# Three edits put into one kernel of a language-model tower: four accumulators ahead of the gelu, query maxima over half of the keys, 31 instead of 32 tiles of routed experts

## The chip, the core and the metric

One core of a Trainium2 chip runs the whole kernel as one launch. The metric is device time in microseconds, the median of several executions. All times below are of that kind, or times inside one profiled execution. TensorE is written PE, VectorE DVE, ScalarE ACT, GpSimd POOL and the queue that issues most of the transfers SP.

## What is computed

The tower takes 2 x 1024 token ids and gives 2 x 1024 x 256 numbers. Five parts follow each other:

```python
x = emb[tokens] + pos_emb[:T]
for l in range(4):                                  # the trunk
    x = x + ssm(layernorm(x), ...)                  # state scan, C, D
    h = gelu(layernorm(x) @ w1[l] + b1[l])          # 256 -> 1024
    x = x + h @ w2[l] + b2[l]                       # 1024 -> 256
h = layernorm(x)
h = h + attention(h)         # 16 heads of 16, rotary, softmax over 1024 keys
h = h + routed(h)            # 16 experts 256 -> 512 -> 256, each token takes its best 2
h = h + retention(h)
h = h + gated(h)             # 8 experts 256 -> 1024 -> 256, all tokens
```

Matrix products in the trunk and the experts are made from float16 parts: a product is hi x hi + hi x lo + lo x hi, three matmuls.

## The kernel before

`tower` calls `trunk`, `rotary_attention`, `routed_experts`, `retention` and `gated_experts`, each a block with its own semaphores and a barrier at its end. Within a block every engine has its program written out by hand; the order of the work is the order in the code, and semaphores alone join the engines.

**Trunk.** The tokens stand in four groups of 512. Two layers make one round of a hardware loop, so a round has K = 8 steps (and a ninth half one), and there are two rounds. Step k works on two things: the feed-forward part of group k-1 and the state part of group k. PE's order in a step is: four `hidden` blocks (f = 0 to 3, six matmuls each), `u`, four more `hidden` blocks, `y_state`, `y_ff` for three of four token tiles, two `turn`s, the last `y_ff`. In the last step of a round there is no `u` and no `y_state`. A `hidden` block writes `pH[:, f % 2, :]`, so from f = 2 on it waits until the gelu of f-2 has read it. ACT makes for each f the gelu (`hf`, a ring of three) and its float16 part `hhi`; DVE makes the rest `hlo` (L370). Between f = 3 and f = 4 DVE does the scan (L385), ACT `hst_hi` (L322) and DVE `hst_lo` (L387). Behind the last `hlo` DVE adds `y_state`'s result to X (L376), which frees `pY` for `y_ff`. `y_ff` waits at its first token tile for all eight `hlo`. `pT[1]`, two banks, holds the turned input of the feed-forward part and is idle from the affine of the step before to the `turn` in this step.

**Attention.** Heads go in four quads of four. The softmax needs the maximum of each query's scores first: a maximum unit (`max_scores`, L1217) is one query tile and one head, two matmuls of 64 rows for the two halves of the keys, into one of two slots of two banks (`pairs`); DVE reduces the 1024 scores to one number in `qa` (`query_max`, L993). There are 32 units a quad. When a quad's are done, PE turns `qa` into `qT`, one `turn_q` per pair of heads (L1228), and ACT copies it (`turned_q`, L901). The scores proper (`scores`, L1244) come two to a step into three banks, the two of a step on different halves of PE's rows; ACT takes the exp (L896); every second step PE adds four of them times the values (`values`, L1255, eight records). Maximum units, turns, outputs (`turn_out`), projections and the next batch's input share the two slots, in the order that `take` hands out; `wait_slot` waits for the reader of the use before last. `LEAD = MU + AHEAD` maximum units stand before the first score, then one goes with each step; the turns of quad d stand at the steps that `turn_steps` gives. From step `FIRST = MAXES - LEAD` on the next batch's projections and norms are worked in, one part every three steps, and after them, from `EARLY` on, the next batch's first maxima.

**Routed experts.** Each token's two picks are sorted by expert into tiles of 256 (`SLOTS`), `NS` of them; a table `eid` gives each tile's expert. Step by step PE does a tile's up products, the turn of the next tile's rows and the down product of the tile before. The steps are: tile 0, a hardware loop of two tiles a round, and the last tile, written out. SP loads 1.5 MB of weights per tile.

Of the kernel before, what the change touches and what calls it, by code (L numbers as in the profile page):

```python
# [26 lines left out]
P = 128  # L27
# [54 lines left out]
def trunk(nc, a, X, ident):  # L82
# [19 lines left out]
    with ExitStack() as ctx:  # L102
# [31 lines left out]
        pU = pT[0][0:S, 0, :]  # L134

# [134 lines left out]
        def _(act):  # L270
# [190 lines left out]
        def _(pe):  # L461
# [17 lines left out]
            def hidden(i, k, f):  # L479
                lj = k // NG  # L480
                if f >= 2:
                    pe.wait_ge(gelu_done, seen(i, k, FT, f - 1))
                for c in range(KD):
                    x_hi, x_lo = xhi[:, 1, c, :], xlo[:, 1, c, :]
                    pe.matmul(pH[:, f % 2, :], w1v(whi[lj], c, f), x_hi, start=(c == 0), stop=False)  # L485
                    pe.matmul(pH[:, f % 2, :], w1v(whi[lj], c, f), x_lo, start=False, stop=False)
                    ins = pe.matmul(pH[:, f % 2, :], w1v(wlo[lj], c, f), x_hi, start=False, stop=(c == KD - 1))
                ins.then_inc(h_done, 1)
# [24 lines left out]
            def y_ff(i, k, t):  # L513
                lj = k // NG
                tok = slice(t * P, (t + 1) * P)
                if t == 0:
                    pe.wait_ge(hlo_done, seen(i, k, FT, FT))
# [4 lines left out]
                for f in range(FT):  # L522
                    ins = three(pY[:, t, :], hhi[:, f, tok], hlo[:, f, tok], w2v(whi[lj], f), w2v(wlo[lj], f), False, f == FT - 1)
# [42 lines left out]
def rotary_attention(nc, a, X, ident, ident16):  # L566
# [24 lines left out]
    AHEAD = 5  # L591
# [35 lines left out]
    def turn_steps(d):  # L627

        return (QSTEPS * d - AHEAD + 1, QSTEPS * d - AHEAD + 2)

# [15 lines left out]
    def main_uses(i, st):  # L646
# [3 lines left out]
        for d in range(1, QUADS):  # L650
            for j in range(2):
                if st == turn_steps(d)[j]:
                    yield "turn", i, 2 * d + j
# [9 lines left out]
    def lead_uses(i):  # L663
# [4 lines left out]
        yield "turn", i, 1  # L668
# [28 lines left out]
    with ExitStack() as ctx:  # L697
# [38 lines left out]
        ob = s.sb("ob", [P, 2, GN])  # L736
        orec = s.sb("orec", [P, 2, GT, FOUR])
# [12 lines left out]
                 "hdev_done lo_done turn2 kT_done qT_done m_done mx_done mturn mq_done sT_done ka_set qa_set exp_done av_done out_copied o_turned "  # L750
# [6 lines left out]
        def seen(i, each, n):  # L757

            return i * each + n
# [24 lines left out]
        def wait_slot(eng, *use):  # L784
# [14 lines left out]
            elif kind == "turn":  # L799
                eng.wait_ge(m["mq_done"], seen(i, PAIRS, k + 1))  # L800
# [32 lines left out]
        def _(pool):  # L833
# [32 lines left out]
            pool.wait_ge(m["mturn"], seen(0, PAIRS, PAIRS))  # L866
# [10 lines left out]
        def _(act):  # L877
# [20 lines left out]
            def turned_q(i, p):  # L898

                act.wait_ge(m["mturn"], seen(i, PAIRS, p + 1))  # L900
# [1836 lines left out]
```

## Time and profile before

| | |
|---|---|
| median of 3 executions | 2753.6 us (2752.56 to 2756.48) |
| the profiled execution | 2747.78 us, its span 2745.9 us |
| PE busy in the span | 2150.7 us (78%) |
| DVE, ACT busy | 1585.1 us (58%), 1326.4 us (48%) |
| mean granted clock | 0.887 |
| trunk | about 64 to 627 us |
| attention | about 628 to 1262 us |
| routed experts | about 1262 to 1665 us |
| retention, gated experts | 1665 to 2008, 2008 to 2746 us |

The span runs from the first to the last instruction. Busy time of PE includes the pipelined tails of matmuls, so a busy PE can still have a free place at the start of the next one. A granted clock of 1.00 is 2.4 GHz, 0.50 is 1.2 GHz; a mean between them says for what share of a stretch each level held. "Idle before" is the time for which an engine had nothing to do ahead of an instruction, and behind the arrow stands what ended it.

### The profile page before, as it was taken

What the parts mean: (1) busy time and instruction counts of PE and PEld (TensorE: products, weight loads), DVE (VectorE), ACT (ScalarE), POOL (GpSimd) and SP (SyncE); (2) the same over time, 40 slices, a digit from 0 to 9 for tenths busy, and PEclk for the clock granted to TensorE, in tenths of its full rate; (3) what the DMA queues carried; (4) which work ended last, traced back from release to release, by engine and by line L of the source; (5) the groups of instructions that cost most, each with busy time, mean ns of one, the idle gap of its engine ahead of it and who ended that gap; (6) DMA issues with size and microseconds to landing.
All of it is one profiled execution on the core that took longest, in us unless ns stands there. A gap on an engine that the chain in (4) does not pass through costs nothing. (4 is left out here: it accounts for less than half of the span.)

```text
span 2745.9 us, 40794 instructions
## 1 busy us (share of the span) xinstructions
PE 2150.7 (78%) x15450; PEld 1325.4 (48%) x15450; DVE 1585.1 (58%) x2691; ACT 1326.4 (48%) x2252; POOL 363.4 (13%) x399
## 2 busy tenths in 40 slices
PE   1888878893688888884799944555379999999998
PEld 1666546662212231222688832443246656566665
DVE  3555456557887768735777746877453333333332
ACT  1545445451456734772566723544144444444453
POOL 3000000003000410000221233244400000000000
PEclk9999989997679987996899976876579999999999
DMA  4010101000000000001677831000020000000000
GB/s 120 1 37 1 38 1 37 1 1 22 1 1 1 1 1 1 1 1 34 217 232 236 240 105 48 1 1 1 16 48 32 32 1 31 32 32 1 31 1 31
DMA packets 104729, 114.61 MB, mean 42 GB/s; under 512 B 33448, under 2 KB 81134, under 8 KB 104430
## 3 DMA queue, kind: packets, MB, share of 16 engines
q1 hardware_dynamic: 90480, 89.22, 10.8%
q0 software_dynamic: 5376, 14.69, 2.1%
q10 hardware_dynamic: 8704, 8.39, 0.9%
q8 instruction: 113, 1.85, 0.3%
q14 instruction: 56, 0.46, 0.1%
HBM read 99.69 MB, written 12.58 MB: 41 GB/s over the span
## 5 line engine op out<-in xcount | busy, mean ns | idle before, releaser
L1503 ACT ACTIVATE moe_hf<-moe_pH,moe_b 128x512 f32<-128x512 f32 x256 | 174.1, 680 | 360.4 <-PE moe_pH L1634 360.4
L993 DVE TENSOR_REDUCE attn_qa<-attn_pair 128x1 f16<-128x1024 f32 x256 | 303.8, 1223 | 67.6 <-PE attn_pair L1217 66.7
L896 ACT ACTIVATE attn_arena<-attn_spare 128x512 f32<-128x512 f32 x512 | 269.5, 606 | 95.0 <-PE attn_spare L1244 94.6
L1593 DVE TENSOR_TENSOR moe_hlo<-moe_hf,moe_hhi 128x512 f16<-128x512 f32 x256 | 177.0, 691 | 192.4 <-ACT moe_hhi L1512 191.1
L1652 PE MATMUL moe_pY<-moe_e_lo,moe_hhi 128*128 128x256 f16 x1024 | 279.3, 273 | 0.0
L1653 PE MATMUL moe_pY<-moe_e_hi,moe_hlo 128*128 128x256 f16 x1024 | 279.3, 273 | 0.0
L1650 PE MATMUL moe_pY<-moe_e_hi,moe_hhi 128*128 128x256 f16 x1024 | 279.2, 273 | 0.0
L1632 PE MATMUL moe_pH<-moe_xhi,moe_e_hi 128*128 128x512 f16 x512 | 197.9, 387 | 30.4 <-ACT moe_hf L1503 13.6
L1217 PE MATMUL attn_pair<-attn_kT,attn_qT 64*128 64x512 f16 x512 | 185.8, 455 | 23.6 <-DVE attn_qa L993 12.8
L1580 DVE SCALAR_TENSOR_TENSOR X<-moe_pY,moe_we,X 128x256 f32<-128x256 f32 x128 | 53.1, 477 | 260.6 <-PE moe_pY L1653 260.6
L1633 PE MATMUL moe_pH<-moe_xlo,moe_e_hi 128*128 128x512 f16 x512 | 197.2, 385 | 0.0
L1634 PE MATMUL moe_pH<-moe_xhi,moe_e_lo 128*128 128x512 f16 x512 | 197.2, 385 | 0.0
L1512 ACT ACTIVATE moe_hhi<-moe_hf 128x512 f16<-128x512 f32 x256 | 160.8, 628 | 7.2
L1244 PE MATMUL attn_spare<-attn_qT,attn_kT 64*128 64x512 f16 x512 | 130.2, 400 | 31.2 <-ACT attn_arena L896 30.9
L2160 PE MATMUL moe_pH<-moe_thi,moe_up_hi 128*128 128x256 f16 x512 | 140.6, 275 | 13.2 <-DVE moe_tlo L2045 13.0
L485 PE MATMUL trunk_pH<-trunk_xhi,trunk_w_hi 128*128 128x512 f16 x256 | 102.5, 400 | 54.7 <-ACT trunk_hf L292 44.7
L1255 PE MATMUL attn_spare<-attn_arena,attn_v 128*32 128x512 f32 x1024 | 140.7, 622 | 0.1
L475 PE MATMUL trunk_pY<-trunk_w_hi,trunk_hhi 128*128 128x256 f16 x512 | 140.4, 274 | 0.0
L477 PE MATMUL trunk_pY<-trunk_w_hi,trunk_hlo 128*128 128x256 f16 x512 | 140.4, 274 | 0.0
L2162 PE MATMUL moe_pH<-moe_thi,moe_up_lo 128*128 128x256 f16 x512 | 140.4, 274 | 0.0
L476 PE MATMUL trunk_pY<-trunk_w_lo,trunk_hhi 128*128 128x256 f16 x512 | 140.3, 274 | 0.0
L2161 PE MATMUL moe_pH<-moe_tlo,moe_up_hi 128*128 128x256 f16 x512 | 140.3, 274 | 0.0
(404 smaller groups left out, 4933.1 us busy)
## 6 DMA issues: line engine op xcount, KB each, us to landing
moe_up_raw<-in_L_ffn_w_gate_proj SPq DMA_DIRECT2D x32, 512.0 KB, 5.2
moe_up_raw<-in_L_ffn_w_up_proj SPq DMA_DIRECT2D x32, 512.0 KB, 7.0
moe_dn_raw<-in_L_ffn_w_down_proj SPq DMA_DIRECT2D x32, 512.0 KB, 3.8
moe_e_raw<-in_L_ffn_W SPq DMA_DIRECT2D x16, 1024.0 KB
trunk_w_raw<-in_L_tok_w SPq DMA_DIRECT2D x10, 1024.0 KB
rows_y<-moe_yo ACTq DMA_DIRECT2D x32, 256.0 KB, 6.3
rows_x<-moe_xn SPq DMA_DIRECT2D x4, 512.0 KB, 3.6
out_h<-X SPq DMA_DIRECT2D x1, 2048.0 KB, 7.5
```

What stands on the lines that cost most here:

```text
L896: act.activation(prob[:, n % NP, :], bank[4 + n % NS], ACT.Exp).then_inc(m["exp_done"], 1)
L993: dve.tensor_reduce(qa[:, t, h, MX, 0:1], slot("max", i, u)[:], AX.XY, ALU.max, negate=True).then_inc(m["mx_done"], 1)
L1217: ins = pe.matmul(to[:, half, :], qT[rows, p, t * P:(t + 1) * P], kT[rows, p, half * GN:(half + 1) * GN], start=True, stop=True)
L1503: act.activation(hf[:, f % NH, :], pH[:, f % 2, :], ACT.Relu, scale=1.0 / WS, bias=b1[:, bass.ds(i * 2 + e, 1), f]).then_inc(m["hf_done"], 1)
L1512: act.activation(hhi[:, n, f, :], hf[:, f % NH, :], ACT.Copy).then_inc(m["hhi_done"], 1)
L1593: dve.tensor_tensor(hlo[:, n, f, :], hf[:, f % NH, :], hhi[:, n, f, :], ALU.subtract).then_inc(m["hlo_done"], 1)
L1632: pe.matmul(out, w_h, xhi[:, c, tok], start=(c == 0), stop=False)
L1633: pe.matmul(out, w_h, xlo[:, c, tok], start=False, stop=False)
L1634: ins = pe.matmul(out, w_l, xhi[:, c, tok], start=False, stop=(c == KD - 1))
L1650: pe.matmul(pY[:, t, :], hhi[:, n, f, ts], whi[e][:, w], start=False, stop=False, skip_group_check=True)
L1652: pe.matmul(pY[:, t, :], hhi[:, n, f, ts], wlo[e][:, w], start=False, stop=False, skip_group_check=True)
L1653: ins = pe.matmul(pY[:, t, :], hlo[:, n, f, ts], whi[e][:, w], start=False, stop=(f == FT - 1 and t % 2 == 1), skip_group_check=True)
```

## The change

In the trunk a hidden block f writes the accumulator f % 4, two in `pH` and two in `pT[1]`, and waits for the gelu of f-4. `y_ff` waits at its first token tile for one `hlo` after the other, just ahead of the matmuls that read it, where it waited for all eight.

In the attention a maximum unit is one query tile, two heads (a pair, on the two halves of PE's rows) and one half of the keys. DVE reduces each head's 512 scores to one number in a new table `mxh`, and behind the last unit of a quad one more reduce, over 64 numbers a partition, joins the halves, negates and writes `qa`. The turn is one for a quad: 16 transposes into both banks of one slot, one wait, and one copy by ACT of 2048 float16 columns. It stands at step 32d-5 (before: 32d-4 and 32d-3), `AHEAD` is 8 instead of 5, and ACT copies after the exps of the same step, where it copied a step later.

In the routed experts `slots` is computed from the number of experts: 31 tiles instead of 32. The steps after the loop are a loop in Python, since the number of tiles is odd: 14 rounds of the hardware loop instead of 15, and two tiles written out behind it instead of one.

```diff
+        hidden_in = [pH[:, 0, :], pH[:, 1, :], pT[1][:, 0, :], pT[1][:, 1, :]]
+        HB = len(hidden_in)
...
-                act.activation(hf[:, f % NH, :], pH[:, f % 2, :], ACT.Gelu, bias=b1[lj][:, f:f + 1],
+                act.activation(hf[:, f % NH, :], hidden_in[f % HB], ACT.Gelu, bias=b1[lj][:, f:f + 1],
...
-                if f >= 2:
-                    pe.wait_ge(gelu_done, seen(i, k, FT, f - 1))
+                if f >= HB:
+                    pe.wait_ge(gelu_done, seen(i, k, FT, f - HB + 1))
...
-                if t == 0:
-                    pe.wait_ge(hlo_done, seen(i, k, FT, FT))
                 if t % 2 == 0:
                     pe.wait_ge(ys_added, seen(i, min(k + 1, K - 1), 2, t // 2 + 1))
...
                 for f in range(FT):
+                    if t == 0:
+                        pe.wait_ge(hlo_done, seen(i, k, FT, f + 1))
...
-    AHEAD = 5
+    AHEAD = 8
...
-        return (QSTEPS * d - AHEAD + 1, QSTEPS * d - AHEAD + 2)
+        return QSTEPS * d - AHEAD + 3
...
-                act.activation(qT[:, pair_place(i, 2 * quad(p // 2) + p % 2), :], slot16(0, "turn", i, p), ACT.Copy).then_inc(m["mq_done"], 1)
+                p = pair_place(i, 2 * quad(d))
+                act.activation(qT[:, p:p + 2, :], slot("turn", i, d)[:].bitcast(F16), ACT.Copy).then_inc(m["mq_done"], 1)
...
-                            if st == turn_steps(d)[j] + 1:
-                                turned_q(i, 2 * d + j)
+                        if st == turn_step(d):
+                            turned_q(i, d)
...
-                dve.tensor_reduce(qa[:, t, h, MX, 0:1], slot("max", i, u)[:], AX.XY, ALU.max, negate=True).then_inc(m["mx_done"], 1)
+                dve.tensor_reduce(mxh[:, d % 2, t, 2 * j:2 * j + 2, half], slot("max", i, u)[:], AX.X, ALU.max).then_inc(m["mx_done"], 1)
+                if u % MU == MU - 1:
+                    dve.wait_ge(m["mx_done"], seen(i, MAXES, u + 1))
+                    dve.tensor_reduce(qa[:, :, FOUR * quad(d):FOUR * (quad(d) + 1), MX, 0], mxh[:, d % 2], AX.X, ALU.max,
+                                      negate=True).then_inc(m["mc_done"], 1)
...
-                for half in range(QH):
-                    ins = pe.matmul(to[:, half, :], qT[rows, p, t * P:(t + 1) * P], kT[rows, p, half * GN:(half + 1) * GN],
+                for h in range(2):
+                    rows = slice(h * AW, (h + 1) * AW)
+                    ins = pe.matmul(to[:, h, :], qT[rows, p, t * P:(t + 1) * P], kT[rows, p, half * GN:(half + 1) * GN],
...
-                pe.wait_ge(m["mx_done"], seen(i, MAXES, (p // 2 + 1) * MU))
-                wait_slot(pe, "turn", i, p)
+                pe.wait_ge(m["mc_done"], seen(i, QUADS, d + 1))
+                wait_slot(pe, "turn", i, d)
+                for j in range(2):
+                    h = FOUR * quad(d) + 2 * j
+                    for t in range(T):
...
-            step((0, NS - 1))
+            for b in range(2 * (NS // 2) - 1, NS):
+                step((0, b))
...
-        slots = (16 + 2 * N // SLOTS) * SLOTS
+        experts = a["L0_ffn_w_gate"].shape[1]
+        slots = (2 * N + experts * (SLOTS - 1)) // SLOTS * SLOTS
```

## Rows read from the trace of the kernel before

**Rows 1.** Windows by stage: length, PE PEld DVE ACT POOL busy, clock, DMA share, GB/s
```profile
64.00:640.00 576.00, 486.67 (x3322) 330.83 (x3322) 322.96 (x715) 275.51 (x426) 42.21 (x68) 0.95 0.06 17
...
778.30:995.70 217.40, 189.34 (x1274) 56.96 (x1273) 161.60 (x197) 157.82 (x302) 46.73 (x17) 0.95 0.00 1
```

**Rows 2.** Windows of two whole trunk steps, columns as before
```profile
239.20:274.10 34.90, 31.13 (x211) 20.78 (x212) 20.93 (x44) 18.05 (x28) 2.53 (x4) 0.95 0.00 1
...
274.10:307.30 33.20, 29.42 (x210) 20.32 (x210) 20.52 (x45) 17.43 (x28) 2.53 (x4) 1.00 0.13 42
```

**Rows 3.** Timeline of PE, one trunk step: start, length, [idle before <-releaser]
```profile
274.08 0.39 PE L485 MATMUL trunk_pH<-trunk_xhi,trunk_w_hi 128*128 128x512 f16 x1 [0.34 <-DVE trunk_xlo L365]
...
283.40 0.39 PE L485 MATMUL trunk_pH<-trunk_xhi,trunk_w_hi 128*128 128x512 f16 x1 [1.15 <-ACT trunk_hf L292]
...
287.21 0.39 PE L485 MATMUL trunk_pH<-trunk_xhi,trunk_w_hi 128*128 128x512 f16 x1 [2.34 <-ACT trunk_hf L292]
...
289.81 0.27 PE L475 MATMUL trunk_pY<-trunk_w_hi,trunk_xhi 128*128 128x256 f16 x1
...
293.74 0.27 PE L520 MATMUL trunk_pY<-trunk_w_hi,trunk_sel 128*128 128x256 f16 x1
```

**Rows 4.** Timelines of ACT and DVE in the same trunk step
```profile
282.66 0.69 ACT L292 ACTIVATE trunk_hf<-trunk_pH,trunk_b 128x512 f32<-128x512 f32 x1 [3.13 <-DVE trunk_hlo L370]
...
286.61 0.68 DVE L387 TENSOR_TENSOR trunk_hst_lo<-trunk_hst,trunk_hst_hi 64x512 f16<-64x512 f32 x1 [0.69 <-ACT trunk_hst_hi L322]
...
291.56 0.69 DVE L370 TENSOR_TENSOR trunk_hlo<-trunk_hf,trunk_hhi 128x512 f16<-128x512 f32 x1 [0.54 <-ACT trunk_hhi L295]
...
292.17 0.68 DVE L376 SCALAR_TENSOR_TENSOR X<-trunk_pY,X 128x512 f32<-128x512 f32 x1
```

**Rows 5.** Timeline of PE, attention, the stall of an undisturbed double step
```profile
896.02 0.39 PE L1244 MATMUL attn_spare<-attn_qT,attn_kT 64*128 64x512 f16 x1 [0.25 <-ACT attn_arena L896]
```

**Rows 6.** Timeline of PE, attention, turns of the second quad's maxima
```profile
819.87 0.39 PE L1244 MATMUL attn_spare<-attn_qT,attn_kT 64*128 64x512 f16 x2
...
822.01 0.60 PE L1217 MATMUL attn_pair<-attn_kT,attn_qT 64*128 64x512 f16 x2 [0.45 <-DVE attn_qa L993]
...
823.75 0.61 PE L1228 MATMUL attn_pair<-ident,attn_qa 128*128 128x128 f16 x8 [1.13 <-ACT attn_qT L901]
...
827.76 0.60 PE L1217 MATMUL attn_pair<-attn_kT,attn_qT 64*128 64x512 f16 x2 [1.02 <-ACT attn_qT L901]
```

**Rows 7.** Windows: first and last turns, an output, an undisturbed double step with and without maxima
```profile
819.87:833.06 13.19, 10.34 (x68) 2.66 (x64) 7.73 (x7) 8.13 (x14) 0.00 (x0) 0.87 0.00 1
...
1193.63:1198.96 5.33, 4.86 (x45) 1.69 (x41) 0.00 (x0) 5.00 (x10) 0.00 (x0) 1.00 0.00 0
...
855.27:861.82 6.55, 5.65 (x40) 1.47 (x38) 5.67 (x7) 4.73 (x9) 0.00 (x0) 1.00 0.00 0
...
894.94:897.55 2.61, 2.36 (x20) 0.48 (x18) 2.36 (x3) 2.06 (x4) 0.00 (x0) 1.00 0.00 0
...
1209.50:1211.89 2.39, 1.92 (x17) 0.44 (x14) 0.00 (x0) 2.07 (x5) 0.00 (x0) 1.00 0.00 0
```

**Rows 8.** Windows of the reduce of L993 alone, second batch's lead-in: DVE, clock
```profile
1030.90:1053.40 22.50, 22.36 (x19) 0.50 0.00 0
```

**Rows 9.** Window of two tiles of the routed experts, all engines
```profile
1463.30:1481.10 17.80, 16.94 (x152) 14.78 (x152) 13.15 (x17) 12.28 (x19) 3.77 (x4) 1.00 0.73 235
```

**Rows 10.** Timelines of PE, last steps of both loop rounds of the trunk
```profile
320.04 0.28 PE L520 MATMUL trunk_pY<-trunk_w_hi,trunk_sel 128*128 128x256 f16 x1 [2.17 <-DVE trunk_hlo L370]
...
324.55 0.27 PE L520 MATMUL trunk_pY<-trunk_w_hi,trunk_sel 128*128 128x256 f16 x1
...
614.41 0.28 PE L520 MATMUL trunk_pY<-trunk_w_hi,trunk_sel 128*128 128x256 f16 x1 [2.17 <-DVE trunk_hlo L370]
...
617.26 0.27 PE L520 MATMUL trunk_pY<-trunk_w_hi,trunk_sel 128*128 128x256 f16 x1
```

**Rows 11.** Timeline of ACT at the same turns
```profile
822.57 1.03 ACT L901 ACTIVATE attn_qT<-attn_pair 128x1024 f16<-128x1024 f16 x1
```

More of the change, by code:

```diff
@@ L480, in hidden @@
                 lj = k // NG
-                if f >= 2:
-                    pe.wait_ge(gelu_done, seen(i, k, FT, f - 1))
+                if f >= HB:
+                    pe.wait_ge(gelu_done, seen(i, k, FT, f - HB + 1))
                 for c in range(KD):
                     x_hi, x_lo = xhi[:, 1, c, :], xlo[:, 1, c, :]
-                    pe.matmul(pH[:, f % 2, :], w1v(whi[lj], c, f), x_hi, start=(c == 0), stop=False)
-                    pe.matmul(pH[:, f % 2, :], w1v(whi[lj], c, f), x_lo, start=False, stop=False)
-                    ins = pe.matmul(pH[:, f % 2, :], w1v(wlo[lj], c, f), x_hi, start=False, stop=(c == KD - 1))
+                    out = hidden_in[f % HB]
+                    pe.matmul(out, w1v(whi[lj], c, f), x_hi, start=(c == 0), stop=False)
+                    pe.matmul(out, w1v(whi[lj], c, f), x_lo, start=False, stop=False)
+                    ins = pe.matmul(out, w1v(wlo[lj], c, f), x_hi, start=False, stop=(c == KD - 1))
                 ins.then_inc(h_done, 1)
@@ L650, in main_uses @@
         for d in range(1, QUADS):
-            for j in range(2):
-                if st == turn_steps(d)[j]:
-                    yield "turn", i, 2 * d + j
+            if st == turn_step(d):
+                yield "turn", i, d
         for n in range(OUTS):
@@ L667, in lead_uses @@
         yield "turn", i, 0
-        yield "turn", i, 1
     PLACE = {}
@@ L970, in _ @@
                     for d in range(1, QUADS):
-                        for j in range(2):
-                            if st == turn_steps(d)[j] + 1:
-                                turned_q(i, 2 * d + j)
+                        if st == turn_step(d):
+                            turned_q(i, d)
                     for n in range(OUTS):
@@ L989, in query_max @@
             def query_max(i, u):
-                t, h = u % MU // FOUR, FOUR * quad(u // MU) + u % FOUR
+                d, t, j, half = u // MU, u % MU // FOUR, u // QH % 2, u % QH
                 dve.wait_ge(m["m_done"], seen(i, MAXES, u + 1))
-                dve.tensor_reduce(qa[:, t, h, MX, 0:1], slot("max", i, u)[:], AX.XY, ALU.max, negate=True).then_inc(m["mx_done"], 1)
+                dve.tensor_reduce(mxh[:, d % 2, t, 2 * j:2 * j + 2, half], slot("max", i, u)[:], AX.X, ALU.max).then_inc(m["mx_done"], 1)
[3 more added lines that the diff above has]
+                                      negate=True).then_inc(m["mc_done"], 1)
             def normalise(i, n):
@@ L1828, in _ @@
                 load((i, 3))
+            for b in range(2 * (NS // 2), NS):
+                load((0, b))
         @block.gpsimd
```

37 lines of the change are left out of this document (17 added, 20 removed).

## The prediction, made before the changed kernel was built

> **What bounds the kernel now.** I read the page first, then the busy time by stage, then the waits and the timeline inside the three stages that the diff touches; the chain of the page only walks the last stage, which is unchanged, so it says nothing here. The stages run one after the other with a barrier between them, so what one stage gains, the end gains. In the trunk PE is busy 487 of 576 us, in the attention of the first batch 189 of 217 [rows 1]: the bound is PE, but PE with stalls, and the stalls decide.
>
> A trunk step lasts 33.2 us, or 34.9 where the granted clock falls to 1.2 GHz within it [rows 2]. In a step PE computes four hidden blocks, then u, then four more, y_state, y_ff. Two stalls, 1.15 and 2.34 us, both wait for a gelu to free one of the two accumulators [rows 3]. But the gelu is not late by itself: gelu 3 waits 3.13 us for DVE, gelu 4 stands behind the scan and hst_hi on ACT; from there ACT and DVE alternate without a gap worth naming to the last hlo (291.56) [rows 4]. That chain doesn't depend on PE, except where a low clock makes PE late.
>
> In the attention two score steps have one stall, of 0.25 us: the fourth score matmul waits for the exp that frees its bank, and after it come a maximum pair and the values [rows 5]. Undisturbed they take 2.61 us; around the turns of the query maxima, and around each transposed output, more [rows 6, 7]. In the lead-in DVE is the bound: 22.36 of 22.5 us busy with 19 maxima, 1.18 us each [rows 8]. In the routed experts PE is busy 16.94 of 17.8 us, for two tiles [rows 9].
>
> **Trunk: four accumulators.** PE runs through all eight hidden blocks: six matmuls each, 1.30 us a block, so they end 11.9 us after the step's start (before: 15.7, from 274.08 to 289.81 [rows 3]). y_state then waits for hst_lo (286.61 + 0.68 = 287.29 [rows 4]), 1.3 us. It takes 3.93 us (289.81 to 293.74 [rows 3]), so it ends at 291.2. y_ff needs the first ys add, which on DVE is queued behind the last hlo: 292.17 + 0.68 = 292.85 [rows 4]. So y_ff starts at about 292.9 instead of 293.74: 0.84 us a step. The stalls of 3.5 us don't go away, they shrink by that and move in front of y_state and y_ff. The new wait per f ahead of y_ff brings nothing in these 14 steps, since the ys add comes after all hlo. 14 x 0.84 = 11.8 us.
>
> Five of the 14 steps have the low clock, 34.9 against 33.2 [rows 2]; it always comes right after the two stalls. The new stalls, 1.3 and 1.7 us, are shorter than 2.34 and stand 3.9 us of dense matmuls apart, and nine steps with the old, longer stalls kept 2.4 GHz all the same; I take all five as gone: 5 x 1.7 = 8.5 us. The bounds are 0 and 8.5.
>
> Two steps (one per loop iteration) have no y_state: there PE idles 2.17 us for the last hlo, and here the wait per f works: the first y_ff can begin when the hidden blocks end, and its last f comes after the last hlo. Before, the second y_ff stood 2.85 us after the first (614.41, 617.26) [rows 10]; now it starts about 2.3 us earlier, twice: 4.6 us. In the first of them the clock fell behind the idle time, 4.51 us instead of 2.85 (320.04, 324.55) [rows 10]: another 1.7. Trunk: 11.8 + 8.5 + 4.6 + 1.7 = 26.6 us, bounds 16 (no clock gain) and 27.
>
> **Attention.** A maximum unit is now one query tile, two heads and half of the keys; its two matmuls use different halves of PE's rows. The trace of before has such a pair: two score matmuls in 0.39 us, where two of one head take 0.60 [rows 6]. DVE still reduces 1024 columns, 1.22 us [rows 8]. In the steady state this gives nothing: the maximum's second matmul shares its rows with the awaited score matmul, so the values start as late as before, and DVE isn't the bound (two maxima in 2.36 us: 1.14 from start to start, 1.22 long, against 2.61 [rows 7]).
>
> At a transposed output (four steps, 6.55 us [rows 7] against 2 x 2.61) the maxima lie on the path three times: the reduce that frees the output's slot starts 0.21 us earlier, and in the next two steps the values follow at once after a pair that is 0.21 us shorter. 0.64 us, for the five outputs per batch that lie among the maxima: 10 x 0.64 = 6.4 us; bounds 0 and 6.4.
>
> The turn: before, one per pair of heads, each with 8 transposes and an ACT copy of 1.03 us [rows 11]. The second turn waits 1.13 us for the copy of the first, and a maximum 1.02 us for the copy of the second, since they share two slots [rows 6]. There are six such places; the first is 13.19 us long, the last 5.33 [rows 7], all six 60.5. Without turns, ten double steps with maxima and four without (2.39 us each [rows 7]) would be 35.7, so they cost 24.8 us, low clock included (0.87 in the first [rows 7]). Now one turn has 16 transposes (0.95 us, from 8 in 0.61 overlapped [rows 6]) and one copy of 2048 columns. Its price isn't in the trace; from 512 columns in 0.60 and 1024 in 1.03 it is 1.9 us. The turn waits 0.3 us for the reduce ahead of it, the values are 1.3 us later, the next scores find ACT in the copy (0.6 us more): 2.0 us a place, four times, 2.0 for the place beside the second batch's norms, 1.1 for the last. That is 11.1, a gain of 13.7 us. Bounds: 1.0 and 3.5 us a place (the copy all hidden, or all exposed with the transposes), a gain of 4 to 19.
>
> The combining reduce (64 values, eight times) is bounded by 0.1 and 0.41 us; DVE's gaps of 0.25 us in a double step cover most of it. If that cover were gone: 3 us.
>
> AHEAD 5 to 8: three more maxima stand ahead of each batch's first score. First batch: 40 x 1.14 (now DVE's own rate) for 37 x 1.18, plus the longer turn: +2.6 us at the first exp. Its last three steps of the PE-bound part go (3 x 1.3 = -3.9), three more maxima lie between the batches (+3.5, less 0.5 for the faster pace), the second batch's first exp is 1.1 later through the long copy, three steps lose their maximum (-0.3). Together +2.5 us. Attention: 6.4 + 13.7 - 2.5 = 17.6 us, bounds 0 and 23.
>
> By the Trainium skill (TensorEngine Tiling (Array Packing), "PSUM Bottleneck") tiling speeds TensorE up but not the emptying of PSUM, which then may become the bound. The trace agrees for the lead-in, and the sum has that; taken for the whole attention it is the second rival.
>
> **Routed experts.** One of 32 tiles goes; its loads, splits and matmuls are all alike. Two tiles take 17.8 us [rows 9]: 8.9 us. PE was the bound, no transfer stands behind it. The loop makes one round less and one tile more is written out, worth 0.4 us at most either way. Smaller tables in the routing: under 0.2 us. Bounds 8.5 and 9.5.
>
> **The sum.** 26.6 + 17.6 + 8.9 = 53.1 us. The profiled execution took 2747.8 us (span 2745.9 and 1.9 around it): 2694.7. It lies 5.8 us below the median of the three runs, 2753.6; the sum is taken off that too, since the edit's cost doesn't depend on it: 2700.5 us.
>
> **Rivals.** (1) The clock in the trunk still falls in as many steps as before. For it: PE still idles 3 us a step; against: never more than 1.7 us at once. It costs the 10.2 us of clock gain: 2711. (2) The attention gives nothing, because DVE empties PSUM at its own rate and the turn's one long copy of 1.9 us stops the exps as long as the two short ones did. For it: DVE is full in the lead-in [rows 8]; against: 0.25 us free in every double step. That takes the 20.1 us and leaves the +2.5: 2721. (3) Both, 2731. (4) Slower: the maximum pairs overlap, PE does less, and the granted clock in the attention's main part falls to 1.2 GHz. The double step would then be about 3.9 us (values 1.0 and four starts of 0.22 us are 1.9; doubled, with a rest of the stall), +1.3 for each of 88, up to 114 us: 2815. It decides from 41 double steps on. Against it: the stretches without maxima have still less work and kept 2.4 GHz. (5) The pairs don't overlap: then only the 6.4 goes, 2707, inside the main case.
>
> **Chances.** The sum, 2692 to 2709: 0.60; rival 1: 0.14; rival 2: 0.13; rival 3: 0.03; rival 4: 0.03; better than 2692 (more stalls go than I count): 0.07. The predicted time is the first's. The range of 8 in 10 takes rivals 1 and 2: 2690 to 2723. A measurement of this kernel can tell 0.2%, about 5.5 us, from no change: faster by more than that 0.94, within it 0.02, slower 0.04.
>
> **What would show it.** Trunk: steps of 32.4 us all at clock 1.00, no wait of a hidden matmul for gelu, new waits of y_state for hst_lo (1.3 us) and of y_ff for the X add (1.7 us). Attention: double steps still 2.61, turns 7.2 instead of 9.4 or more, outputs 5.9 instead of 6.55, maxima 1.14 apart in the lead-in, first exp 2.6 us later. Routed: 31 tiles, same period. I am wrong if waits on the hidden matmuls remain, if a turn costs over 3.5 us, or if a stage that isn't touched moves.

## The result, and the profile after

The changed kernel takes 2688.23 us (median; 2686.05 to 2693.16) against 2753.08 us: ratio 0.9765, 95% interval 0.9748 to 0.9782. The gain is 64.9 us where 53.1 were predicted, and the time lies 1.8 us under the range's low end. Between the two profiled executions it is 58.4 us (2689.38 against 2747.78). One line of the page after, busy time by engine:

```profile
PE 2096.9 (78%) x15374; PEld 1318.2 (49%) x15374; DVE 1572.5 (59%) x2691; ACT 1319.0 (49%) x2235; POOL 361.2 (13%) x397
```

Set side by side, stage for stage (the first instruction of one to the first of the next, us):

| stretch | before | after | difference | predicted |
|---|---|---|---|---|
| trunk, first hidden block to the attention's first statistics | 556.4 | 530.0 | -26.4 | -26.6 |
| attention's set-up, to the first maximum (not edited) | 104.4 | 106.9 | +2.5 | 0 |
| first maximum to the routed block's first statistics | 530.6 | 503.7 | -26.9 | -17.6 |
| routed experts, to retention's first statistics | 398.3 | 386.4 | -12.0 | -8.9 |
| retention (not edited) | 325.1 | 329.5 | +4.4 | 0 |
| gated experts, to the end (not edited) | 759.3 | 759.1 | -0.2 | 0 |

The three edited stretches gained 65.3 us for the 53.1 of the sum: 9.3 more in the attention, 3.1 more in the routed experts. Two stretches that nobody edited moved, by +2.5 and +4.4 us, which the prediction had named as a sign of being wrong.

**Trunk.** Windows of two whole steps, columns as in [rows 1], which answer to [rows 2], and PE's timeline of the second of them and of the round's last step, which answer to [rows 3] and [rows 10]:

```profile
233.63:266.01 32.38, 29.43 (x211) 20.40 (x212) 20.83 (x44) 17.80 (x28) 2.53 (x4) 1.00 0.01 1
266.01:298.40 32.39, 29.41 (x210) 20.37 (x210) 20.42 (x45) 17.43 (x28) 2.53 (x4) 1.00 0.15 49
```

```profile
265.99 0.39 PE L488 MATMUL trunk_pH<-trunk_xhi,trunk_w_hi 128*128 128x512 f16 x1 [0.34 <-DVE trunk_xlo L367]
...
277.67 0.38 PE L490 MATMUL trunk_pT<-trunk_xhi,trunk_w_lo 128*128 128x512 f16 x1
279.26 0.28 PE L477 MATMUL trunk_pY<-trunk_w_hi,trunk_xhi 128*128 128x256 f16 x1 [1.21 <-DVE trunk_hst_lo L389]
...
284.82 0.28 PE L521 MATMUL trunk_pY<-trunk_w_hi,trunk_sel 128*128 128x256 f16 x1 [1.46 <-DVE X L378]
...
308.81 0.27 PE L521 MATMUL trunk_pY<-trunk_w_hi,trunk_sel 128*128 128x256 f16 x1
```

No hidden block waits. The two stalls, now 1.21 and 1.46 us, stand ahead of y_state and y_ff; every step but the first of each round has the clock at 1.00. In the round's last step y_ff (308.81) follows the hidden blocks at once, where 2.17 us stood before.

**Attention.** Windows of an output's four steps, an undisturbed double step and a turn's six steps, which answer to [rows 7]; then the turn in the timeline of all engines, which answers to [rows 6]:

```profile
782.14:788.05 5.91, 5.25 (x40) 1.35 (x36) 5.35 (x7) 4.73 (x9) 0.00 (x0) 1.00 0.01 3
...
788.05:790.66 2.61, 2.35 (x20) 0.48 (x17) 2.30 (x3) 2.07 (x4) 0.00 (x0) 1.00 0.00 0
...
793.27:802.94 9.67, 8.10 (x68) 2.33 (x66) 7.16 (x7) 7.97 (x13) 0.00 (x0) 1.00 0.01 2
```

```profile
795.29 1.05 PE L1233 MATMUL attn_pair<-ident,attn_qa 128*128 128x128 f16 x16 [0.34 <-DVE attn_mxh L994]
...
796.38 1.88 ACT L904 ACTIVATE attn_qT<-attn_pair 128x2048 f16<-128x2048 f16 x1 [0.62 <-PE attn_pair L1233]
...
798.80 0.39 PE L1250 MATMUL attn_spare<-attn_qT,attn_kT 64*128 64x512 f16 x1 [0.71 <-ACT attn_arena L898]
```

Outputs (5.91), double steps (2.61), the copy (1.88) and a turn's price (9.67 less 3 x 2.61 = 1.84; predicted 2.0) are as forecast. What isn't forecast is at the slow clock. The first eight score steps of each batch (the expectations below speak of nine, which take 0.2 to 0.7 us more) and the four from step 120 of the second, first before, then after:

```profile
778.32:792.44 14.12, 12.57 (x57) 2.59 (x56) 9.01 (x8) 10.70 (x18) 0.00 (x0) 0.65 0.00 1
1054.54:1068.02 13.48, 13.23 (x58) 2.76 (x58) 9.01 (x8) 9.32 (x17) 0.00 (x0) 0.62 0.01 1
1230.14:1241.20 11.06, 9.82 (x60) 3.81 (x56) 2.67 (x4) 5.11 (x11) 0.00 (x0) 0.85 0.01 1
```

```profile
757.92:769.11 11.19, 10.48 (x57) 2.20 (x58) 9.03 (x8) 9.51 (x17) 0.00 (x0) 0.72 0.01 1
1018.10:1028.60 10.50, 10.24 (x57) 2.26 (x58) 9.03 (x8) 8.26 (x16) 0.00 (x0) 0.74 0.00 1
1181.81:1191.39 9.58, 8.35 (x60) 3.34 (x57) 2.67 (x4) 5.11 (x11) 0.00 (x0) 1.00 0.01 2
```

A batch starts behind a lead-in in which PE idles at 1.2 GHz; for its first steps PE is nearly full (13.23 of 13.48 us in the second batch, 12.57 of 14.12 in the first) and is the bound. There the second matmul of a maximum is no cover under somebody's wait, it is length. PE's timeline at 1.2 GHz, first before, then after; two matmuls of one head last 1.03 to 1.06 us, a pair on different rows 0.63 to 0.64 where it stands alone:

```profile
1054.95 1.06 PE L1217 MATMUL attn_pair<-attn_kT,attn_qT 64*128 64x512 f16 x2
...
1056.22 1.03 PE L1217 MATMUL attn_pair<-attn_kT,attn_qT 64*128 64x512 f16 x2
```

```profile
1018.50 0.63 PE L1222 MATMUL attn_pair<-attn_kT,attn_qT 64*128 64x512 f16 x2
...
1021.75 0.64 PE L1222 MATMUL attn_pair<-attn_kT,attn_qT 64*128 64x512 f16 x2
```

The work is shorter and the clock also returns earlier in the stretch (0.74 for 0.62): 2.9 and 3.0 us. Between the batches, last score to first score, 58.6 us became 55.2.

**Retention.** Its 4.4 us belong to the one trace of before and not to the edit: in all 17 other traces, of the changed kernel and of the experiments below, retention is 0.5 to 5.1 us longer than in that one, and in the kernel before with four harmless copies more (e16) it is 3.2 longer. It can be a part of why the medians differ by more than the profiled executions do; no second trace of before shows it.

### The profile page after: what moved, and what is told of

It is laid out like the page before. It is cut to its first block and busy times, and to the rows that moved or that the text cites. A ratio compares the mean times of both kernels' runs of the same rounds, so it can differ in the third digit from the quotient of the medians.

```text
span 2687.5 us, 40562 instructions
## 1 busy us (share of the span) xinstructions
PE 2096.9 (78%) x15374; PEld 1318.2 (49%) x15374; DVE 1572.5 (59%) x2691; ACT 1319.0 (49%) x2235; POOL 361.2 (13%) x397
## 3 DMA queue, kind: packets, MB, share of 16 engines
q8 instruction: 112, 1.84, 0.3%
## 5 line engine op out<-in xcount | busy, mean ns | idle before, releaser
L994 DVE TENSOR_REDUCE attn_mxh<-attn_pair 128x2 f32<-128x1024 f32 x256 | 299.5, 1217 | 42.4 <-PE attn_pair L1222 42.2
L1638 PE MATMUL moe_pH<-moe_xhi,moe_e_hi 128*128 128x512 f16 x512 | 197.9, 387 | 30.3 <-ACT moe_hf L1509 13.7
L1586 DVE SCALAR_TENSOR_TENSOR X<-moe_pY,moe_we,X 128x256 f32<-128x256 f32 x128 | 53.1, 477 | 260.0 <-PE moe_pY L1659 260.0
L1250 PE MATMUL attn_spare<-attn_qT,attn_kT 64*128 64x512 f16 x512 | 140.1, 394 | 41.2 <-ACT attn_arena L898 36.9
L1222 PE MATMUL attn_pair<-attn_kT,attn_qT 64*128 64x512 f16 x512 | 131.0, 443 | 41.6 <-DVE attn_mxh L994 37.3
L1250 PEld LDWEIGHTS attn_spare<-attn_qT,attn_kT 64*128 64x128 f16 x512 | 34.2, 93 | 207.0 <-ACT attn_arena L898 178.9
```

Source lines behind the costliest of these rows:

```text
L994: dve.tensor_reduce(mxh[:, d % 2, t, 2 * j:2 * j + 2, half], slot("max", i, u)[:], AX.X, ALU.max).then_inc(m["mx_done"], 1)
L1250: pe.matmul(bank[4 + n % NS], kT[rows, p, kt * P:(kt + 1) * P], qT[rows, p, half * GN:(half + 1) * GN], start=True, stop=True).then_inc(m[ ...
L1638: pe.matmul(out, w_h, xhi[:, c, tok], start=(c == 0), stop=False)
```

## The experiments

Each gain below is the median against the median of the kernel before on the same chip (2750.7 to 2752.6 us); "by stages" is the two traces' difference from the first maximum to the routed block's first statistics.

**The three parts alone (e1, e2, e3), and all together (e4).** Each is the part's share of the diff.

> The kernel before with the trunk's edit alone (four accumulators, a wait per f ahead of y_ff). Theory A, by the prediction's steps: 26.6 us less than before, steps of 32.4 us, granted clock 1.00 in all of them from the second on. Rival B, part of the trunk's gain hangs on the other parts or is scatter of the clock: a gain that differs from 26.6 by more than 5 us. The attention and the routed experts in its trace must stand as before (24.5 and 12 us longer than in the changed kernel); where they move without an edit, the size of that is the scatter.

> The kernel before with the attention's edit alone (half-key units, one turn of four heads, AHEAD 8). The prediction gave it 17.6 us. Theory A, from the two traces: the pairs also shorten PE's work where PE is slow and bound, at each batch's first nine steps (3 us twice) and between the batches (3.5 us), so 24 to 27 us. Rival B, that surplus is scatter of the granted clock in the two executions compared: about 17.6 us here, and the first nine steps of a batch at 13.5 to 14 us as before.

> The kernel before with the routed experts' edit alone (31 tiles for 32). The prediction gave it 8.9 us, one tile. The traces show 12.0 us between the stage's ends. Theory A: one tile and nothing else, 8.5 to 9.5 us, and the other 3 us come and go with the clock. Rival B: the loop's end, the shorter tables or the tiles' period (17.72 for 17.82 us per pair) bring the rest: 11 to 12.5 us here as well.

> The changed kernel once more, on the same chip as its three parts alone. Theory A, the stages stand behind barriers and their gains add: the sum of the three parts' gains within 3 us, and 60 to 65 us in all. Rival B, a part gives or takes something only beside the others (by the clock that a stage hands to the next): the sum of the three misses it by more than 3 us.

Medians: trunk 2731.59 us (-19.1; ratio 0.9910 to 0.9936), attention 2725.83 (-24.9; 0.9897 to 0.9923), routed 2742.78 (-8.0; 0.9961 to 0.9982), all 2687.52 (-63.2; ratio 0.9768, 0.9756 to 0.9781). The medians of the parts sum to 52.0, 11 us short of the whole, so the rule "within 3 us" fell and rival B of e4 holds. By the median rival B of e1 holds too (7.5 us off 26.6), and the routed tile's 8.0 us (10.1 by its stage) fits neither theory of e3. The attention's 24.9 us is theory A of e2. In their own stages they do add: trunk -26.3, attention -27.8, routed -10.1 are 64.1; in the whole the same stretches give 25.8 + 27.1 + 11.6 = 64.5. The trunk alone gives part back where nothing was edited: in its trace the first batch's scores are 1.9 us longer, the gap 1.3, the second batch's scores 3.0, retention 3.5. The 3.0 are the four steps from step 120 of the second batch, at the slow clock:

```profile
1207.10:1221.22 14.12, 12.86 (x60) 4.28 (x57) 2.67 (x4) 5.11 (x11) 0.00 (x0) 0.64 0.00 1
```

**The attention's edits, one by one.** e5 is the kernel before with the new units alone. e6 is the attention's edit with the units of before:

```diff
-                    ins = pe.matmul(to[:, h, :], qT[rows, p, t * P:(t + 1) * P], kT[rows, p, half * GN:(half + 1) * GN],
+                    ins = pe.matmul(to[:, half, :], qT[rows, p, t * P:(t + 1) * P], kT[rows, p, half * GN:(half + 1) * GN],
...
-                pe.wait_ge(m["mc_done"], seen(i, QUADS, d + 1))
+                pe.wait_ge(m["mx_done"], seen(i, MAXES, (d + 1) * MU))
```

where `rows` is one head's, and `for half in range(QH)` the loop. e7 is the attention's edit with `AHEAD = 5`.

> The kernel before with the half-key units alone: the maximum's two matmuls on different halves of PE's rows, the combining reduce, but still two turns a quad and AHEAD 5. The prediction gave the pairs 6.4 us, all at the outputs. Theory A: they also pay wherever PE is the bound at 1.2 GHz, 3 us in the first nine score steps of each batch and about 4 us between the batches, so 14 to 17 us from the first maximum to the end of the attention, and the first nine steps take 10.5 to 11.2 us. Rival B, the surplus of the attention belongs to the turn or to AHEAD: 6 us here, and the first nine steps at 13.5 to 14 us.

> The attention's edit without its pairs: one turn of a whole quad and AHEAD 8, but a maximum unit is one head against all keys, as before (no combining reduce). The prediction gave the turns 13.7 us and took 2.5 us for AHEAD. Theory A, the surplus is the pairs': 10 to 12 us less than before from the first maximum on, the first nine steps at 13.5 to 14 us, the turns at 9.7 to 10.5 us for three double steps. Rival B: 18 us or more, with the first nine steps at 10.5 us, since the longer lead-in or the later turn brings the clock back sooner.

> The attention's edit with AHEAD 5 for 8: three maxima fewer stand ahead of each batch's first score, and the turn comes three steps later. By the prediction AHEAD costs 2.5 us, so 2.5 us faster than with AHEAD 8 (first score of batch 0 3.4 us earlier, the gap between the batches about the same or shorter). Rival B: the turn, now two steps from the scores that need it, leaves the one long copy of 1.88 us no room, and each of six places costs 1 us or more: 3 us or more slower than with AHEAD 8, the start being earlier all the same.

Pairs alone: -15.4 us (by stages -18.1), for the 6.4 of the prediction; the first eight steps take 12.50 and 10.57 us. That is near theory A's 14 to 17 us (a little above it by stages) and far from rival B's 6, but the first batch's start is shorter by 1.6 us, not by 3. Full units with one turn: 5.6 us slower than before (ratio 1.0016, 1.0004 to 1.0028; by stages +6.3), which neither theory had. The double step itself had grown. Window of one, and its PE timeline:

```profile
902.51:905.33 2.82, 2.78 (x20) 0.66 (x17) 2.36 (x3) 2.06 (x4) 0.00 (x0) 1.00 0.00 0
```

```profile
899.69 0.39 PE L1242 MATMUL attn_spare<-attn_qT,attn_kT 64*128 64x512 f16 x2
899.91 0.59 PE L1214 MATMUL attn_pair<-attn_kT,attn_qT 64*128 64x512 f16 x2
900.35 0.80 PE L1242 MATMUL attn_spare<-attn_qT,attn_kT 64*128 64x512 f16 x2
```

The same place in the kernel before:

```profile
894.94 0.60 PE L1244 MATMUL attn_spare<-attn_qT,attn_kT 64*128 64x512 f16 x3
895.17 0.59 PE L1217 MATMUL attn_pair<-attn_kT,attn_qT 64*128 64x512 f16 x2
```

Before, the third score matmul of a double step started 0.23 us after the first two (it is the third of the x3), beside the maximum, though it stands behind the maximum in PE's program; here it starts 0.66 us after them, when both matmuls of the maximum are through. AHEAD went from odd to even, so that the unit beside it is the even head, on the rows that this score wants. AHEAD 5 with everything else (e7): -23.6 us, 1.3 slower than AHEAD 8 by the gains and 2.4 by the times themselves, though by stages 2.7 faster (-30.5 for -27.8). The two readings disagree: the traced execution of e7 is the fastest of its six (2725.71 us), that of e2 the second slowest of its five. Neither theory is borne out, and what AHEAD costs is less than this can tell.

**The heads swapped (e9).** e6 with the heads of a pair in the other order, in both places:

```diff
-                t, h = u % MU // FOUR, FOUR * quad(u // MU) + u % FOUR
+                t, h = u % MU // FOUR, FOUR * quad(u // MU) + (u % FOUR ^ 1)
```

> The full-key units with one turn and AHEAD 8 once more, but with the two heads of a pair taken in the other order. With AHEAD 8 the units fell on the other parity of the score steps, so that both maximum matmuls stood on the rows (0 to 63) that the third score matmul wants, and the double step took 2.82 us for 2.61. Theory A, the rows are the cause: with the heads swapped 2.61 again, 12 to 16 us less than without the swap, and the first nine steps of a batch at 13.5 to 14 us, since the clock is the same matter as before. Rival B, the later turn or the fuller queue on DVE is the cause: 2.8 us still, and no gain over the unswapped kernel.

2742.04 us: 9.8 less than before (by stages 9.4), 15.4 less than unswapped. Windows of the first eight steps and of a double step:

```profile
783.53:797.78 14.25, 13.55 (x56) 2.57 (x58) 9.01 (x8) 9.64 (x17) 0.00 (x0) 0.60 0.00 1
895.96:898.57 2.61, 2.36 (x20) 0.48 (x17) 2.36 (x3) 2.06 (x4) 0.00 (x0) 1.00 0.00 0
```

The double step is back at 2.61: the rows were the cause, theory A holds. This kernel is the attention's whole edit less the pairs (and their combining reduce), so they are worth 24.9 - 9.8 = 15.1 by the medians, or 2742.04 - 2725.83 = 16.2 by the times themselves, and 18.4 by stages, as in e5. In the first batch the start is slow again (14.25); in the second it wasn't (10.93 us), against the expectation.

By stretches, e2 against e9, the 18.4 us are: 1.9 in the first lead-in, 2.9 in the first batch's first eight steps, 4.2 in the rest of that batch, 3.4 between the batches, 0.4 in the second batch's first eight steps, 3.7 in its rest, and 1.9 from the last score to the routed block.

**Where the pairs pay.** Pairs in two of the four quads of units, full units in the others (`if d in FULL`, the code of e9): the first two quads have pairs in e13 (early), the last two in e14 (late).

> The attention's edit alone, with pairs in the first two quads of a batch's units only; the last two have full-key units (heads swapped, so that they don't fall on the third score matmul's rows). The first two quads are the units of the lead-in, of the first 24 score steps and of the gap between the batches; of the ten outputs only two stand among them. All pairs gave 18.4 us over none. Theory A, the pairs pay where PE is the bound at 1.2 GHz: 9 to 12 us over none here, that is 6 to 9 us slower than all pairs, the first nine steps at 11.2 to 11.7 us (first batch) and 10.3 to 10.6 (second) as with all pairs. Rival B, by the prediction, they pay at the outputs: 3 to 4 us over none, 14 us slower than all pairs, the first nine steps as without pairs (14.3 in the first batch).

> The reverse: full-key units in the first two quads, pairs in the last two, among which eight of the ten outputs stand. Theory A: 5.1 us for the eight outputs and at most 3 us more over no pairs, 10 to 13 us slower than all pairs, the first batch's first nine steps at 14 to 14.6 us. Rival B: nearly all of the 18 us, with the first nine steps at 11.2 us, since the longer lead-in brings it.

By the times themselves, early: 2735.30 us, 6.7 less than no pairs and 9.5 more than all; late: 2740.81, 1.2 less than no pairs, which isn't clear of the noise (2739.39 to 2742.24 against 2739.52 to 2746.62). By stages 7.9 and 3.5 less than no pairs, and both lose 3 to 4.5 us at a batch's end, which all pairs do not. Windows of the first batch's first eight steps and of the four from step 120 of the second, early and then late:

```profile
783.42:794.77 11.35, 10.64 (x57) 2.18 (x58) 9.03 (x8) 9.51 (x17) 0.00 (x0) 0.71 0.01 1
1211.54:1225.66 14.12, 12.86 (x62) 4.29 (x58) 2.67 (x4) 5.11 (x11) 0.00 (x0) 0.64 0.00 1
```

```profile
786.70:799.82 13.12, 12.41 (x56) 2.54 (x58) 9.02 (x8) 9.65 (x17) 0.00 (x0) 0.65 0.01 1
1219.19:1231.83 12.64, 11.37 (x60) 3.90 (x58) 2.67 (x4) 5.11 (x11) 0.00 (x0) 0.73 0.01 1
```

The first batch's start follows the kind of unit that stands in it: 11.2 to 11.7 us wherever the units of the lead-in and the start are pairs and a quad has one turn, 13.1 to 14.6 with full units. In the second batch it is 10.2 to 10.6 against 10.9 to 13.5. The places of slow clock outweigh the eight outputs, as theory A has it, but its sizes were too large: 6.7 (7.9 by stages) for 9 to 12 us early, and 1.2 (3.5) for 5 to 8 late, where the eight outputs do give their 0.64 us each and the batches' ends take it back. The two halves (6.7 + 1.2) don't sum to the whole's 16: part of the pairs' worth is there only with all of them. A place for it is the end of the second batch: 9.58 us at clock 1.00 in all eight traces with pairs throughout, and more (11.06 to 14.12) in eight of the ten with full units somewhere, though the batch's last maximum stands about 30 steps earlier. Why the clock falls there the runs don't say.

**The trunk's wait per f (e8).** Four accumulators, but one wait as before:

```diff
+                if t == 0:
+                    pe.wait_ge(hlo_done, seen(i, k, FT, FT))
...
-                    if t == 0:
-                        pe.wait_ge(hlo_done, seen(i, k, FT, f + 1))
```

> The trunk's edit alone, but with the one wait for all eight hlo ahead of y_ff, as before, in place of a wait per f. Theory A, by the prediction: the fourteen steps stay at 32.4 us at clock 1.00, as the X add comes after all hlo anyhow; the last step of each loop round loses its 2.3 us, and the first of them the 1.7 us of clock: 4.6 to 6.3 us more than the trunk's edit whole. Rival B, the wait per f also does something in the fourteen: more than 7 us, or steps longer than 32.5 us. Rival C, it does nothing: as the edit whole.

2738.84 us (-13.0). The trunk gains 20.2 us in the trace for 26.3, 6.1 less; the fourteen steps stay at 32.4 us and, but for the first of each round, at 1.00. PE's timeline of the first round's last step shows the old stall and, behind it, 4.43 us for 2.85 to the next y_ff:

```profile
312.23 0.39 PE L523 MATMUL trunk_pY<-trunk_w_hi,trunk_sel 128*128 128x256 f16 x1 [2.17 <-DVE trunk_hlo L372]
316.66 0.27 PE L523 MATMUL trunk_pY<-trunk_w_hi,trunk_sel 128*128 128x256 f16 x1
```

Theory A holds: the 6.1 us lie within its 4.6 to 6.3, all of it in the two last steps.

**Three accumulators (e10).**

```diff
-        hidden_in = [pH[:, 0, :], pH[:, 1, :], pT[1][:, 0, :], pT[1][:, 1, :]]
+        hidden_in = [pH[:, 0, :], pH[:, 1, :], pT[1][:, 0, :]]
```

> The trunk's edit alone with three accumulators for four. By the queues a step has then one stall of 2.5 us (the eighth hidden block waits for the fifth gelu) and one of 0.5 ahead of y_ff, and ends as with four: 32.4 us. Theory A, by the prediction's reason for the clock (a single long stall takes it, two short ones don't): several of the fourteen steps at 0.95 and 1.5 us longer, the trunk 5 to 9 us longer than with four. Rival B, it is the sum of the idle time that counts, or the clock has nothing to do with the stalls: all steps at 32.4 us and 1.00, the trunk as long as with four (within 1 us).

2735.58 us (-16.2). Windows of two steps side by side, and the stall of the second in PE's timeline:

```profile
169.20:201.50 32.30, 29.42 (x211) 20.34 (x212) 18.39 (x42) 15.61 (x26) 2.53 (x4) 1.00 0.09 29
201.50:235.40 33.90, 31.11 (x211) 21.21 (x212) 19.91 (x43) 16.76 (x27) 2.53 (x4) 0.95 0.04 2
```

```profile
214.83 0.39 PE L488 MATMUL trunk_pH<-trunk_xhi,trunk_w_hi 128*128 128x512 f16 x1 [2.34 <-ACT trunk_hf L294]
```

Six of the fourteen steps fall to the low clock for a while and last 1.1 to 1.2 us more than the same steps of e1, and the trunk is 6.7 us longer than with four accumulators (by the medians the gain is 16.2 us for 19.1). The idle time of a step is about the same (32.30 - 29.42 = 2.88 us here, 32.39 - 29.41 = 2.98 in the changed kernel); only how it is cut up differs. Theory A holds, and it supports the 8.5 us that the prediction counted for the clock. The other traces agree: after the first step of a round, none of the steps has the low clock in the six traces with four accumulators, and five to seven have it in each of the eleven with two.

**The add ahead of the last but one hlo.** The changed kernel with one more edit (e11), and the same with AHEAD 5 (e12):

```diff
-                    if k:
-                        for f in range(FT // 2, FT):
+                    for f in range(FT // 2, FT):
+                        if f == FT - 2 and k < K:
+                            add(i, k, 0, ys_done, ys_added)
+                        if k:
                             h_low(i, k - 1, f)
                     if k < K:
-                        add(i, k, 0, ys_done, ys_added)
                         add(i, k, 1, ys_done, ys_added)
```

> The changed kernel with one more edit: the first ys add moved on DVE from behind the last hlo to ahead of the last but one. It tests the reading that y_ff waits for that add only because of DVE's queue. Theory A: y_ff starts where y_state ends, at 17.2 us of the step for 18.8, the wait per f covers the last hlo: 14 x 1.6 = 22 us less than the changed kernel, steps of 30.8 us. Rival B, another chain is next (xlo for the next step's hidden blocks, behind the norms on DVE): steps of 31.5 to 32.4 us, under 12 us.

> As the run before, with AHEAD 5 for 8. Theory A, AHEAD costs 2.7 us by the stages of the two traces without the other parts: 2 to 3 us less than with AHEAD 8. Rival B, the start of a batch and the stages' clocks eat it: no difference beyond 1.5 us either way.

2665.86 us, 21.7 below the changed kernel (2687.52 in e4): the fastest of all, ratio to before 0.9680 (0.9654 to 0.9707), and theory A's 22 us. Window of a step and DVE's timeline in it:

```profile
257.60:288.40 30.80, 29.24 (x211) 20.46 (x210) 20.38 (x45) 17.45 (x29) 2.53 (x4) 1.00 0.11 42
```

```profile
272.99 0.68 DVE L378 SCALAR_TENSOR_TENSOR X<-trunk_pY,X 128x512 f32<-128x512 f32 x1
273.62 0.69 DVE L372 TENSOR_TENSOR trunk_hlo<-trunk_hf,trunk_hhi 128x512 f16<-128x512 f32 x1
274.86 0.69 DVE L372 TENSOR_TENSOR trunk_hlo<-trunk_hf,trunk_hhi 128x512 f16<-128x512 f32 x1 [0.55 <-ACT trunk_hhi L297]
```

The add takes the place of a gap of 0.55 us, the last hlo isn't later, and y_ff starts where y_state ends. Here the wait per f, idle in the changed kernel's fourteen steps, does its work. AHEAD 5 takes 2670.0 us (2665.66 to 2671.52), 4.1 more, which neither theory had; by stages it is 3.1 less, and again its traced execution is its fastest.

**The routed loop's place in ACT's program.** e15 is the attention's edit and e16 the kernel before, with 8 and 4 of these in the attention's set-up:

```diff
+            for j in range(8):
+                act.activation(pad[:, j:j + 1], bias[:, j:j + 1], ACT.Copy)
```

> The attention's edit alone with eight small copies more on ACT in the attention's set-up; everything after them stands eight instructions later in ACT's program. Theory A, the place of the routed loop in ACT's program sets what its branch back takes (0.24 us or 0.14): here or in the next run the routed pairs of tiles go over from one of 17.72 and 17.82 us to the other. Rival B, it is something else in the edit: 17.72 here.

> The kernel before with four small copies more on ACT in the attention's set-up. Theory A, as for the run before: one of the two goes over. Rival B, something else in the edit: 17.82 us a pair here. The time otherwise as before (the copies are 0.1 to 0.3 us each).

Pairs of tiles in windows of the trunk's (e1) and of the attention's kernel (e2), neither of which edits this loop, and ACT's first split behind the branch back, in e1, e2 and e15:

```profile
1407.85:1425.67 17.82, 16.94 (x153) 14.78 (x153) 13.17 (x17) 12.30 (x19) 3.79 (x4) 1.00 0.74 238
```

```profile
1407.91:1425.62 17.71, 16.93 (x152) 14.79 (x153) 13.17 (x17) 12.30 (x19) 3.79 (x4) 1.00 0.77 243
```

```profile
1420.89 1.06 ACT L1885 ACTIVATE moe_up_hi<-moe_up_raw 128x1024 f16<-128x1024 f32 x1 [0.97 <-ACT moe_yo L1897]
```

```profile
1420.84 1.06 ACT L1885 ACTIVATE moe_up_hi<-moe_up_raw 128x1024 f16<-128x1024 f32 x1 [0.87 <-ACT moe_yo L1897]
```

```profile
1420.74 2.00 ACT L1888 ACTIVATE moe_up_hi<-moe_up_raw 128x1024 f16<-128x1024 f32 x2 [0.97 <-ACT moe_yo L1900]
```

ACT idles 0.97 us around its branch in every kernel with two turns a quad and 0.87 with one, and eight instructions more bring the 0.97 back, with pairs of tiles at 17.82 us again. So 0.1 us a round, about 1.4 in all, hangs on how many instructions stand ahead of the loop in ACT's program: nothing else differs between e2 and e15. e16 stayed at 0.97, which decides nothing. The time of the one execution of e15 was 2730.94 us, of e16 2751.47.

## Why the prediction was wrong

**The trunk** was right in its terms: 26.4 us for 26.6, steps of 32.4 for 32.4, the stalls 1.21 and 1.46 us for 1.3 and 1.7, y_ff in the round's last step 2.33 us earlier for 2.3 (e8). That it fits within 0.2 us is partly luck, since the trunk with two accumulators takes 556.1 to 560.7 us in the eleven traces that have it. The clock term was a bet between 0 and 8.5 us, with a reason behind it: shorter stalls, apart from each other, don't take the clock. e10 tests just that and bears it out here; rival 1 is out.

**The turns and AHEAD** came out right in sum. The prediction's +2.5 for AHEAD has 2.0 us of the pairs' faster pace in it (37 x 0.04 in the lead-in and 0.5 between the batches). Without pairs, then, it says 13.7 - 4.5 = 9.2 us, and e9 measured 9.8 by the medians and 9.4 by stages. The turn's price is as forecast. AHEAD's sum is luck: e2 against e7, which differ in AHEAD alone, give +2.7 by stages, but the first batch's first eight steps take 0.4 us less for the forecast's 3.9, and the time between the batches gets 3.3 us shorter where the forecast has 3.0 longer. It put three more maxima there. But the next batch's first maxima also begin three steps earlier, two in a step, and the traces have 35 reduces between the last score and the first for 37. Five of them now stand ahead of the last score, where there was none, and the first batch's last steps take 1.8 us more. The errors nearly cancel.

**The failed step is the worth of the maximum pairs.** "In the steady state this gives nothing", and then 6.4 us at the outputs; with the pace 8.4. Measured were 18 us by stages and 15 to 16 by medians (e5, e9 against e2). The steady state gives nothing and the outputs give 0.64 each, as forecast. But the sum priced the pairs in the score steps at 2.4 GHz alone, though its own rows showed a stage with a mean clock of 0.95 [rows 1] and a lead-in at 0.50 [rows 8], and its own AHEAD term speaks of the first batch's "PE-bound part". At 1.2 GHz PE is the bound for a batch's first steps and a pair saves 0.4 us. Of the 18.4 us of e2 against e9, the lead-in and the batches' later steps, which the prediction did count, hold 9.8 for its 8.4. The other 8.6 are the two starts (2.9 and 0.4), the time between the batches (3.4) and the stretch behind the last score (1.9). How they fall varies: e5 against before has 1.6 and 2.9 at the starts, 1.8 between the batches and nothing behind the last score, but 1.5 at the second batch's end, where the clock isn't lost. That the clock comes back earlier or isn't lost is read from the traces; why it falls in the later places isn't shown. For all of this the prediction gave no term, and "better than 2692" got 0.07 as a nameless remainder. Rival 4 had the right quantity, pairs and clock, with the wrong sign: less work for PE did not cost the clock. The 9.3 us that the attention gave beyond its sum would alone have left the time inside the range, at 2691.2 us; the routed stage's 3.1 took it below.

Rival 2 went by a rule of the Trainium skill (TensorEngine Tiling (Array Packing), "PSUM Bottleneck"): tiling doesn't speed up the emptying of PSUM. The trace agrees with it in the lead-in, where DVE sets the pace: its reduces stand 1.14 us apart for 1.18, no more. At a batch's start PE sets the pace, and there the pairs pay. The same page of the Trainium skill, under "Key Properties", says that tiles work independently of each other. The trace agrees: a pair on different rows takes 0.63 us at 1.2 GHz where two matmuls on the same rows take 1.03. e6 against e9 is the other half of it here, jobs on the same rows that wait for each other, at 0.21 us a double step.

**The routed tile** was worth what was said: e3 shortens the stretch from the first to the last up product by 8.8 us for 8.9. Two things beside it were left out. The stage's end, last up product to retention, is about 1.0 us shorter in every trace with 31 tiles (58.5 to 58.6 for 59.5 to 59.7); the prediction allowed 0.4 for the tail and 0.2 for tables. And the attention's edit moved the loop in ACT's program, 1.4 us (e15). Together 2.4 of the stage's 3.1 us. The stage's 12.0 us lie outside the stated bounds of 8.5 to 9.5; of those 12.0, 1.4 are the attention's edit and not this one.

**What stays open:** why the clock falls at the second batch's end in some kernels; what makes the 1.0 us at the routed stage's end; and whether the set-up's 2.5 us are the edit's. Of the last: with the old attention the set-up took 104.0 to 105.9 us in six traces, with the whole edit 104.2 to 109.9 in seven.

## What to carry to other kernels

Price a change to PE's work at both levels of the clock: look for the stretches behind an idle lead-in, where the granted clock is 0.5 and PE is full, because there work that is hidden elsewhere counts in full, and at twice its length. When a stall is cleared and the wait moves in front of another instruction, read what is queued ahead of the releaser: here one line moved on DVE brought 22 us more, nearly as much as the trunk's edit. And where two heads' work shares the array, check which rows stand beside each other after every change of an offset: three units more of lead cost 15 us by that alone (e6, e9).

## What the runs showed of the hardware

- An instruction loop that nobody edited ran 0.1 us a round longer or shorter by what stands ahead of it in ACT's program: 0.97 against 0.87 us idle around the branch (e1, e2, e15).
- About equal idle time in a trunk step took the clock in six of the fourteen steps when 2.34 us of it came in one piece, and in none behind a round's first step when it came as 1.21 and 1.46 us (e10 against e1).
- A matmul on free rows started 0.22 us ahead of one that stands before it in PE's program and has other rows (895.17 against 895.39 us, the second matmul of the maximum, before); where the rows were the same it waited for both (e6).
- The same four steps take 9.58, 11.06, 12.64 or 14.12 us by the clock that they meet (1.00, 0.85, 0.73, 0.64); which of these it is goes with what stands far ahead of them in the program.
